# Gated cross-attention with a feed-forward block: the last tiles' probabilities turned by VectorE instead of TensorE

## The chip, the cores and the metric

One core of one Trainium2 chip. The metric is the device time of one execution in microseconds (us), lower is better; it is the median of the runs shown. Engines: PE is TensorE, DVE VectorE, ACT ScalarE, POOL GpSimd, SP the engine whose queue issues the DMAs.

## What is computed

```
x   = x + tanh(g_xattn) * attention(layernorm(x), ctx, mask)      # x: 4 x 256 x 256, ctx: 4 x 1601 x 256
x   = x + tanh(g_ffn)   * ffn(layernorm(x))
attention(h, c, m): s = where(m, h @ c.T / 16, -1e30); softmax(s) @ c     # keys and values are both ctx
ffn(h): (gelu(f8(h) @ f8(Wg)) * (f8(h) @ f8(Wl))) -> f8 @ f8(Wo)         # 256 -> 2 x 1024 -> 256
```

## The kernel before

The 1024 query rows are eight tiles j of 128, two to each batch (b = j // 2). A batch has 1601 keys: twelve tiles t of 128 in three groups g = 0, 1, 2 of four, and a tail of 65 (g = 3). Float32 products are made of two parts, high and low, of which the small-by-small one is left out: ACT writes the high part (a rounded copy) and DVE the low part (the difference).

Each engine goes through a list of steps written out by hand (`SP_ORDER`, `ACT_ORDER`, `DVE_ORDER`, `POOL_ORDER`, `PE_ORDER`), in that order and no other; semaphores counted from these lists tie the engines together. The letters:

- **C, X, T, N** are fills: PE transposes something into one of three PSUM banks (`ring`), ACT copies the high part out, DVE the low part, which frees the bank. C is context of batch 0 and the tails of all, X the centred queries, N the normed rows ahead of the feed-forward block. **T j:g** turns the probabilities of tile j: four transposes of 128x128 from `sp` (line 734), high part line 479, low part line 601. A fill's bank follows from its place in the list.
- **D b:g** turns context of batches 1 to 3 (`BLOCKED`): it is loaded by 32x32 blocks into `cb` (b steps on SP, four DMAs each, line 356), and DVE turns it with one 32x32 block transpose of 128x1024 (line 608).
- **S j:c** scores, on PE (lines 747 to 752), c = 0, 1 full chunks of 512 keys, c = 2, 3 smaller ones. **M j:h** on DVE adds the mask's bias, takes the maximum and writes `sp` (line 618); **P** is the row's bound (line 626); **E** on ACT is the exponential over the row of `sp` (line 514).
- **R b:g, Z b:g** on ACT and POOL split the context for weighing. c steps on SP load it. **V j:g** weighs it with the turned probabilities (lines 769 and 773): eight matmuls with the high part, four with the low one.
- **O, A, U** on DVE close a tile (factor, sum, statistics), **Q** on POOL and **L** on ACT norm it.
- **H i** are the sixteen steps of the feed-forward block's first layer (line 793), **Y j** the projections (line 809), **W, I** round the weights on ACT, DVE and POOL (w steps on SP load them), **B b** on ACT turns the mask into the bias (lines 502 to 508), **K** centres the queries, **J** spreads the gates.

`sp` holds two tiles' rows of probabilities, by j % 2. `mask_max(j)` waits until the transposes of tile j - 2 have read it (`turned_by`). In batch 0 key 12p + t lies in partition p of tile t (contiguous for the load); in the others key 128t + p does. The tail of the row is 65 keys in either case.

Of the kernel before, what the change touches and what calls it, by code (L numbers as in the profile page):

```python
# [5 lines left out]
def gated_cross_attention_ffn(  # L6
# [66 lines left out]
    def steps(text):  # L73
# [4 lines left out]
        c2:3 b3:1 c2:0 c2:1 b3:0 c2:2 w2 b3:2 m3 c3:0 c3:3 w3 c3:1 c3:2 w4 w5 o0 o2 o1 o3 o5 o4 o6 o7""")
    ACT_ORDER = steps("""
        R0:1 K0 R0:3 C0:6 C0:2 C0:3 R0:0 X0 C0:1 J C0:0 K1 C0:5 C0:4 B0 K2 X1 R0:2 X2 D1:1 E0 D1:0 T0:2 T0:0  # L80
        T0:1 R1:0 E1 D1:2 T0:3 B1 W0 T1:3 T1:0 C1:6 K3 T1:2 D2:1 R1:1 R1:3 T1:1 E2 X3 D2:0 T2:0 R1:2 T2:1
        T2:3 T2:2 D2:2 W1 B2 C2:6 E3 L0 K4 T3:0 T3:2 R2:0 E4 T3:3 D3:1 X4 T3:1 D3:0 R2:3 T4:2 W2 R2:2 T4:3
        T4:1 T4:0 R2:1 E5 D3:2 B3 C3:6 T5:2 L1 T5:1 T5:0 T5:3 R3:0 R3:1 W3 E6 R3:2 N0 T6:2 L3 L2 T6:1 R3:3
        E7 T6:0 N1 W4 H0 T6:3 T7:0 T7:1 T7:2 T7:3 H1 H2 W5 L5 L4 L6 H3 N2 H4 L7 H5 H6 N3 H7 H8 H9 H10 H11
        H12 H13 H14 H15""")
    DVE_ORDER = steps("""
        G0 C0:6 C0:2 C0:3 G1 X0 C0:1 C0:0 C0:4 C0:5 G2 M0:0 X1 D1:1 M0:1 P0 X2 D1:0 M1:0 M1:1 O0 T0:0 P1
        T0:1 D1:2 T0:2 T0:3 G3 M2:0 W0 C1:6 O1 T1:3 T1:0 D2:1 A0 M2:1 U0 T1:2 P2 M3:0 D2:0 X3 T1:1 T2:0 A1
        D2:2 T2:3 T2:1 T2:2 M3:1 P3 O2 W1 C2:6 M4:0 G4 U1 M4:1 T3:2 T3:0 P4 O3 D3:1 A2 T3:3 D3:0 X4 T3:1
        M5:0 M5:1 T4:2 W2 T4:3 P5 A3 D3:2 O4 T4:0 U2 T4:1 U3 O5 C3:6 T5:2 M6:0 T5:1 M6:1 A4 T5:3 P6 T5:0 U4  # L90
        W3 M7:1 M7:0 T6:2 P7 T6:1 A5 T6:0 O6 W4 O7 H0 T6:3 T7:0 A6 T7:1 T7:2 U5 H1 T7:3 U6 H2 W5 A7 U7 H3 H4
        H5 H6 H7 H8 H9 Y0 H10 H11 H12 H13 H14 Y1 H15 Y2 Y3 Y4 Y5 Y6 Y7""")
    POOL_ORDER = steps("""
        Z0:3 F0 Z0:1 Z0:0 F1 Z0:2 D1:1 D1:0 Z1:0 D1:2 F2 F3 I0 D2:1 Z1:3 Z1:1 D2:0 Z1:2 Q0 D2:2 I1 F4 Q1
        Z2:0 D3:1 Z2:3 D3:0 Z2:2 Z2:1 D3:2 I2 Q3 Z3:0 Q2 Z3:1 I3 Z3:2 Z3:3 I4 Q5 Q4 Q6 Q7 I5""")
    PE_ORDER = steps("""
        C0:6 C0:2 C0:3 X0 C0:1 J C0:0 C0:5 C0:4 S0:1 S0:0 X1 S0:3 S0:2 X2 S1:0 S1:1 S1:3 S1:2 T0:0 T0:1 T0:2
        S2:1 V0:0 S2:0 T0:3 V0:1 V0:2 T1:3 V0:3 T1:0 S2:2 C1:6 S3:0 S3:1 T1:2 S2:3 X3 T1:1 V1:3 S3:3 V1:2
        V1:0 T2:0 S3:2 V1:1 T2:3 T2:1 T2:2 S4:1 V2:0 S4:0 V2:3 C2:6 V2:1 V2:2 S4:2 T3:2 T3:0 T3:3 S4:3 S5:0
        S5:3 T3:1 S5:2 X4 S5:1 V3:3 V3:2 T4:2 V3:1 V3:0 T4:3 T4:1 T4:0 S6:0 S6:1 V4:2 C3:6 V4:3 T5:2 T5:1  # L100
        V4:1 V4:0 T5:3 T5:0 S6:3 S6:2 N0 S7:0 S7:2 V5:2 S7:3 S7:1 T6:2 V5:3 V5:1 T6:1 V5:0 T6:0 N1 T6:3 V6:1
        V6:0 H0 T7:0 T7:2 V6:2 V6:3 T7:1 H1 H2 T7:3 V7:1 V7:2 V7:0 V7:3 N2 H3 H4 H5 H6 N3 H7 H8 H9 H10 Y0
        H11 H12 H13 H14 H15 Y1 Y2 Y3 Y4 Y5 Y6 Y7""")
# [757 lines left out]
```

## Time and profile before

| | |
|---|---|
| median of 3 runs | 124.03 us (123.87 to 124.36) |
| the profiled execution's own time | 124.17 us |
| its span, first to last instruction | 122.4 us |
| busy: PE, DVE, ACT, POOL | 117.3, 91.9, 90.6, 94.3 us |
| DMA moved | 17.51 MB, 143 GB/s on average |
| granted TensorE clock | full (2.4 GHz) throughout |

The page shows each engine's busy time. Matmuls are pipelined and their ends modelled, so the time that a group of them costs is read from its start to the next group's start. The chain of waits follows back from the last instruction what each one waited for; an engine that fills this chain sets the time.

### The profile page before, as it was taken

How to read it: one execution, taken by the hardware profiler on the slowest of the kernel's cores; microseconds unless marked ns; L12 is line 12 of the kernel's file. 1: busy time of each engine (PE TensorE's matmuls, PEld its weight loads, DVE VectorE, ACT ScalarE, POOL GpSimd, SP SyncE). 2: the span in 40 equal slices, each digit the busy share in tenths (PEclk: the TensorE clock that was granted, in tenths of full speed). 3: DMA queues.
4: the chain of work that ended last, by engine and by line, in shares of the span. 5: the costliest groups of instructions: out<-in, count | busy, mean ns of one | idle time of the engine just before them, and what ended most of it. 6: DMA issues, size and time to landing. Idle time of an engine off the chain costs nothing.

```text
span 122.4 us, 2482 instructions
## 1 busy us (share of the span) xinstructions
PE 117.3 (96%) x824; PEld 101.2 (83%) x824; DVE 91.9 (75%) x210; ACT 90.6 (74%) x138; POOL 94.3 (77%) x71
## 2 busy tenths in 40 slices
...
GB/s 96 330 312 193 180 240 143 255 239 206 221 238 230 236 208 296 198 311 157 34 185 162 0 202 141 101 78 0 0 161 11 8 0 0 0 0 43 0 168 140
DMA packets 28969, 17.51 MB, mean 143 GB/s; under 512 B 19608, under 2 KB 28060, under 8 KB 28956
## 3 DMA queue, kind: packets, MB, share of 16 engines
...
q8 instruction: 7, 0.11, 0.5%
q14 instruction: 6, 0.05, 0.2%
...
HBM read 16.29 MB, written 1.05 MB: 142 GB/s over the span
## 4 chain that ended last, share of the span: by engine, by line
PE 88%; DMA 5%; ACT 2%; SPq 1%; DVE 1%; issue 0%
PE pv L769 20%; PE ring L734 12%; PE pv L773 10%; PE scores L747 10%; PE scores L751 10%; PE scores L752 10%; PE scores L793 9%; PE ring L809 6%; DMA cn<-in_ctx_dram 5%; PE pv L793 1%; PE ring L793 1%; ACT chl_a L494 1%; PE ring L732 1%; DVE cTl_a L601 1%; ACT gate L542 0%; ACT x2T L528 0%
## 5 line engine op out<-in xcount | busy, mean ns | idle before, releaser
L479 ACT ACTIVATE pT_hi<-ring 128x512 fp32r<-128x512 f32 (+1 forms) x32 | 15.5, 513 | 11.6 <-PE ring L734 11.5
L601 DVE TENSOR_TENSOR pT_lo<-ring,pT_hi 128x512 fp32r<-128x512 f32 (+1 forms) x32 | 18.1, 580 | 5.2 <-ACT pT_hi L479 5.1
L421 POOL TENSOR_TENSOR chl_a<-cn,chl_a 128x1024 fp32r<-128x1024 f32 x8 | 19.2, 2404 | 1.1 <-ACT chl_a L494 1.1
L618 DVE CUSTOM_DVE_ANT_0 sp<-scores,bias 128x1024 f32<-128x1024 f32 (+1 forms) x16 | 15.6, 981 | 5.3 <-PE scores L752 4.6
L421 POOL TENSOR_TENSOR chl_b<-cn,chl_b 65x256 fp32r<-65x256 f32 (+1 forms) x8 | 13.3, 1661 | 7.3 <-ACT chl_b L494 7.2
L769 PE MATMUL pv<-chl_a,pT_hi 128*128 128x256 f32 x128 | 18.4, 286 | 0.0
L769 PEld LDWEIGHTS pv<-chl_a,pT_hi 128*128 128x128 f32 x128 | 16.4, 189 | 0.6 <-issue 0.3
L734 PE MATMUL ring<-ident,sp 128*128 128x128 f32 (+1 forms) x104 | 14.8, 272 | 0.0
L514 ACT ACTIVATE sp<-sp,nb,sc 128x1601 f32<-128x1601 f32 x8 | 13.8, 1726 | 1.3 <-DVE nb L626 1.1
L436 POOL TENSOR_TENSOR wq<-ws,wg 128x1024 bf16<-128x1024 f32 x6 | 14.3, 2390 | 0.5
L429 POOL TENSOR_TENSOR cTl_a<-cr,cTh_a 128x1024 fp32r<-128x1024 f32 x6 | 14.4, 2401 | 0.1
L435 POOL TENSOR_TENSOR ws<-ws,wg 128x1024 f32<-128x1024 f32 x6 | 14.3, 2388 | 0.1
L751 PE MATMUL scores<-cTl_a,xT_hi 128*128 128x512 f32 x32 | 12.6, 395 | 0.0
L752 PE MATMUL scores<-cTh_a,xT_lo 128*128 128x512 f32 x32 | 12.6, 395 | 0.0
L734 PEld LDWEIGHTS ring<-ident,sp 128*128 128x128 f32 (+1 forms) x104 | 12.1, 140 | 0.6
L769 PE MATMUL pv<-chl_b,pT_hi 128*128 128x256 f32 (+1 forms) x80 | 12.4, 286 | 0.0
L793 PE MATMUL scores<-x2T,wq 128*128 128x512 fp8e4 x48 | 11.5, 379 | 0.1
L608 DVE STREAM_TRANSPOSE cr<-cb 128x1024 f32<-128x1024 f32 x9 | 11.1, 1234 | 0.0
L769 PEld LDWEIGHTS pv<-chl_b,pT_hi 128*128 128x128 f32 (+1 forms) x80 | 10.9, 190 | 0.3
L747 PE MATMUL scores<-cTh_a,xT_hi 128*128 128x512 f32 x32 | 10.7, 416 | 0.0
L773 PE MATMUL pv<-chl_a,pT_lo 128*128 128x256 f32 x64 | 10.2, 280 | 0.0
L651 DVE TENSOR_TENSOR act<-scores,gate 128x512 fp8e4<-128x512 f32 x12 | 8.2, 689 | 2.0 <-ACT gate L542 2.0
...
## 6 DMA issues: line engine op xcount, KB each, us to landing
...
```

What stands on the lines that cost most here:

```text
L421: nc.gpsimd.tensor_tensor(chl(b, g)[0:parts, :, D:2 * D], cn[0:parts, t0:t1, :], chl(b, g)[0:parts, :, 0:D].bitcast(f32), ALU.subtract).th ...
L429: nc.gpsimd.tensor_tensor(cT(b, g, False), cr[:, slot, :, :], cT(b, g, True).bitcast(f32), ALU.subtract).then_inc(d_lo, 1)
L479: nc.scalar.activation(dst, bank_view(f, size), ACT.Copy, scale=-FOLD if f[0] == "X" else 1.0).then_inc(hi_ready, 1)
L601: nc.vector.tensor_tensor(dst, bank_view(f, size), hi.bitcast(f32), ALU.subtract).then_inc(freed, 1)
L618: nc.vector.tensor_tensor_reduce(out=sp[:, j % 2, cols], in0=banks[:, at_col:at_col + cols.stop - cols.start], in1=bias[:, b % 2, cols], s ...
L734: last = nc.tensor.transpose(dst, src, ident[0:parts, 0:parts])
L747: nc.tensor.matmul(dst, xT_hi[:, b % 2, q, k, :], hi[:, k, :], start=(k == 0), stop=False)
L751: nc.tensor.matmul(dst, xT_hi[:, b % 2, q, k, :], lo[:, k, :], start=False, stop=False)
L752: last = nc.tensor.matmul(dst, xT_lo[:, b % 2, q, k, :], hi[:, k, :], start=False, stop=(k == KD - 1))
L769: nc.tensor.matmul(pv[:, 0:D], pT_hi[0:parts, t, :], ctx[0:parts, t - t0, D * part:D * (part + 1)], start=(g == first and t == t0 and part ...
L773: last = nc.tensor.matmul(pv[:, 0:D], pT_lo[0:parts, t, :], ctx[0:parts, t - t0, 0:D], start=False, stop=(g == last_g and t == t1 - 1))
L793: last = nc.tensor.matmul(banks[part], w1[:, part, k, P * (i % HT):P * (i % HT + 1)], x2T[:, k, tokens], start=(k == 0), stop=(k == KD - 1))
```

## The change

The nine fills T 5:0 to 7:2 leave PE. After E of tiles 5, 6 and 7, sixteen DMAs on SP (step p, `move_p`) copy the row of probabilities inside SBUF: 32 queries by 384 keys each, so that keys of partition block i lie in partitions 32i to 32i + 31. The destination `pb` is the memory of `cb`, after all D. DVE then turns one group at a time (step B on DVE, `turn_p`) with a 32x32 block transpose of 128x512, whose source steps by twelve elements, straight into the ring's bank. ACT and DVE take high and low part from there as before. The tails (g = 3) stay on PE.

So that a partition block's keys are one contiguous run, batches 2 and 3 (`PT_KEYS`) use keys 12p + t, too: their context is loaded in longer runs, and the transposes of tile 4, which stay on PE, load columns twelve elements apart. `mask_max` of tile 7 waits on PE only for the tail of tile 5; B of tile 5 stands ahead of it on DVE. All five lists are redrawn.

```diff
+    MOVED = (5, 6, 7)
+    PT_KEYS = (2, 3)
...
     SP_ORDER = steps("""
-        c0:1 x0 c0:3 c0:0 x1 c0:2 m0 x2 b1:1 b1:0 c1:0 b1:2 m1 x3 w0 c1:3 b2:1 c1:1 b2:0 c1:2 b2:2 w1 m2
-        c2:3 b3:1 c2:0 c2:1 b3:0 c2:2 w2 b3:2 m3 c3:0 c3:3 w3 c3:1 c3:2 w4 w5 o0 o2 o1 o3 o5 o4 o6 o7""")
+        c0:1 x0 c0:3 c0:0 x1 w0 c0:2 m0 x2 b1:1 b1:0 c1:0 c1:3 b1:2 x3 w1 m1 m2 b2:1 c1:1 b2:0 w2 c1:2 b2:2
+        c2:3 b3:1 c2:1 b3:0 c2:0 b3:2 w3 c3:1 c2:2 m3 c3:3 w4 p5 c3:0 p6 c3:2 p7 w5 o3 o0 o1 o2 o5 o4 o6 o7""")
     ACT_ORDER = steps("""
-        R0:1 K0 R0:3 C0:6 C0:2 C0:3 R0:0 X0 C0:1 J C0:0 K1 C0:5 C0:4 B0 K2 X1 R0:2 X2 D1:1 E0 D1:0 T0:2 T0:0
+        R0:1 K0 R0:3 C0:3 X0 C0:2 R0:0 C0:1 C0:0 C0:6 W0 K1 C0:5 C0:4 B0 K2 X1 J R0:2 X2 E0 D1:1 T0:2 R1:0
...
+        D3:2 T4:0 T4:3 R3:1 C3:6 B3 R2:2 W3 N0 T5:3 T4:2 E6 L2 T5:1 T5:0 R3:0 L3 T5:2 W4 E7 N1 T6:0 R3:3
+        R3:2 T6:3 T6:1 H0 T6:2 H1 T7:3 T7:2 T7:0 H2 L5 H3 T7:1 L4 W5 N2 L6 H4 L7 H5 N3 H6 H7 H8 H9 H10 H11
     DVE_ORDER = steps("""
...
-        M5:0 M5:1 T4:2 W2 T4:3 P5 A3 D3:2 O4 T4:0 U2 T4:1 U3 O5 C3:6 T5:2 M6:0 T5:1 M6:1 A4 T5:3 P6 T5:0 U4
-        W3 M7:1 M7:0 T6:2 P7 T6:1 A5 T6:0 O6 W4 O7 H0 T6:3 T7:0 A6 T7:1 T7:2 U5 H1 T7:3 U6 H2 W5 A7 U7 H3 H4
+        M5:0 M5:1 P5 X4 T4:1 O4 O3 O5 T4:3 T4:0 A3 C3:6 U2 U3 M6:0 M6:1 P6 T5:3 W3 T4:2 B5:1 O6 B5:2 B5:0
+        T5:1 A4 T5:0 M7:1 M7:0 P7 T5:2 W4 B6:0 U4 A5 B6:1 T6:0 T6:3 B6:2 T6:1 O7 H0 T6:2 U5 H1 T7:3 A6 B7:2
+        B7:0 T7:2 T7:0 B7:1 U6 T7:1 H2 A7 U7 H3 W5 H4 H5 H6 H7 H8 H9 H10 H11 H12 Y0 H13 H14 Y1 H15 Y2 Y3 Y4
     POOL_ORDER = steps("""
...
+        Q1 I2 Z2:3 D3:0 F4 D3:2 Z2:0 Z2:2 Q3 Q2 I3 Z3:1 Z3:0 Z3:3 Z3:2 Q5 I4 Q4 Q6 Q7 I5""")
     PE_ORDER = steps("""
-        C0:6 C0:2 C0:3 X0 C0:1 J C0:0 C0:5 C0:4 S0:1 S0:0 X1 S0:3 S0:2 X2 S1:0 S1:1 S1:3 S1:2 T0:0 T0:1 T0:2
+        C0:3 X0 C0:2 C0:1 C0:0 C0:6 S0:1 C0:5 C0:4 S0:0 J S0:2 S0:3 X1 X2 S1:1 S1:0 S1:3 T0:2 T0:0 T0:1 S1:2
...
-        S5:3 T3:1 S5:2 X4 S5:1 V3:3 V3:2 T4:2 V3:1 V3:0 T4:3 T4:1 T4:0 S6:0 S6:1 V4:2 C3:6 V4:3 T5:2 T5:1
-        V4:1 V4:0 T5:3 T5:0 S6:3 S6:2 N0 S7:0 S7:2 V5:2 S7:3 S7:1 T6:2 V5:3 V5:1 T6:1 V5:0 T6:0 N1 T6:3 V6:1
-        V6:0 H0 T7:0 T7:2 V6:2 V6:3 T7:1 H1 H2 T7:3 V7:1 V7:2 V7:0 V7:3 N2 H3 H4 H5 H6 N3 H7 H8 H9 H10 Y0
+        V3:3 S5:1 S5:3 S5:0 X4 V3:1 S5:2 T4:1 V3:0 V3:2 T4:3 T4:0 S6:0 C3:6 S6:1 V4:3 N0 T4:2 S6:2 T5:3 S6:3
+        V4:1 S7:3 T5:1 S7:2 V4:0 T5:0 T5:2 V4:2 S7:0 S7:1 V5:0 N1 T6:0 V5:1 V5:3 V5:2 T6:3 T6:1 H0 H1 T6:2
+        V6:0 V6:3 V6:1 T7:3 T7:2 V6:2 H2 T7:0 H3 V7:3 T7:1 V7:2 V7:0 V7:1 N2 H4 H5 H6 N3 H7 H8 H9 H10 H11
+        H12 Y0 H13 H14 H15 Y1 Y2 Y3 Y4 Y5 Y6 Y7""")
...
+    pe_fill = counted([s for s in PE_ORDER if not (s[0] == "T" and s[1] in MOVED and s[2] < NG - 1)], "XCTN")
+    slot = {s: n for n, s in enumerate(fills)}
...
+        pb = cb[:, :, :, :].rearrange("p a b c -> p (a b c)").rearrange("p (s m c) -> p s m c", s=2, m=P // Q)
...
-                rows = ctx_2048[b, 0:NF * P, :].rearrange("(t p) d -> p t d" if b in BLOCKED else "(p t) d -> p t d", t=NF)
+                rows = ctx_2048[b, 0:NF * P, :].rearrange("(t p) d -> p t d" if b in BLOCKED and b not in PT_KEYS else "(p t) d -> p t d", t=NF)
...
+            def move_p(j):
+                sp_eng.wait_ge(exp_ready, act_e[("E", j)])
+                sp_eng.wait_ge(turned, len(turns))
+                if j - 2 in MOVED:
+                    sp_eng.wait_ge(p_turned, max(dve_b[("B", j - 2, g)] for g in range(NG - 1)))
+                run = NF * Q
+                for i in range(P // Q):
+                    for m in range(P // Q):
+                        sp_eng.dma_start(pb[Q * i:Q * (i + 1), j % 2, m, :],
+                                         sp[Q * m:Q * (m + 1), j % 2, run * i:run * (i + 1)]).then_inc(p_in[MOVED.index(j)], 16)
...
+            def turn_p(j, g):
+                f = ("T", j, g)
+                n = slot[f]
+                before = fills[n - RING]
+                if before[0] == "N":
+                    dve.wait_ge(n_freed, act_n[before])
+                else:
+                    dve.wait_ge(freed, dve_lo[before])
+                dve.wait_ge(p_in[MOVED.index(j)], 16 * (P // Q) ** 2)
+                src = pb[:, j % 2, :, :].rearrange("p m (k t) -> p t m k", t=NF)[:, GT * g:GT * (g + 1), :, :]
+                dst = ring[n % RING][:, :].rearrange("p (t m k) -> p t m k", t=GT, m=P // Q)
+                nc.vector.transpose(dst, src).then_inc(p_turned, 1)
...
+                    if g < NG - 1 and j // QT in BLOCKED and j // QT in PT_KEYS:
+                        rows = sp[:, j % 2, 0:NF * P].rearrange("p (k t) -> p t k", t=NF)
+                        cols = [rows[:, t, :] for t in range(t0, t1)]
```

## Rows read from the trace of the kernel before

**Rows 1.** The page: busy us (share) x instructions; shares of the ending chain.

```profile
PE 117.3 (96%) x824; PEld 101.2 (83%) x824; DVE 91.9 (75%) x210; ACT 90.6 (74%) x138; POOL 94.3 (77%) x71
...
PE 88%; DMA 5%; ACT 2%; SPq 1%; DVE 1%; issue 0%
```

**Rows 2.** The chain that ended last, in time order: start us, us, what.

```profile
79.87 0.27 PE scores L747 x2
...
80.67 0.46 PE scores L747 x2
...
82.07 0.44 PE ring L734 x4
82.50 0.24 PE pv L769 x2
82.86 0.95 PE pv L769 x8
...
84.28 0.44 PE ring L734 x4
...
89.90 0.88 PE scores L793 x4
```

**Rows 3.** DVE's timeline, 60 to 70 us: start, us, engine, line, operation, out<-in.

```profile
60.84 1.21 DVE L618 CUSTOM_DVE_ANT_0 sp<-scores,bias 128x1024 f32<-128x1024 f32 x1
...
61.98 0.75 DVE L618 CUSTOM_DVE_ANT_0 sp<-scores,bias 128x577 f32<-128x577 f32 x1
...
62.66 0.69 DVE L601 TENSOR_TENSOR pT_lo<-ring,pT_hi 128x512 fp32r<-128x512 f32 x1
63.27 2.07 DVE L647 TENSOR_SCALAR wg<-wg 128x1024 f32<-128x1024 f32 x1
65.26 0.28 DVE L601 TENSOR_TENSOR pT_lo<-ring,pT_hi 65x128 fp32r<-65x128 f32 x1
65.46 0.26 DVE L626 TENSOR_SCALAR nb<-mx,nsc 128x1 f32<-128x1 f32 x1
65.64 0.47 DVE L642 SCALAR_TENSOR_TENSOR xs<-pv,fo,xs 128x256 f32<-128x256 f32 x1
66.03 1.23 DVE L608 STREAM_TRANSPOSE cr<-cb 128x1024 f32<-128x1024 f32 x1
67.19 0.17 DVE L630 TENSOR_SCALAR vl<-mx 128x1 f32<-128x1 f32 x1
...
67.78 0.68 DVE L601 TENSOR_TENSOR pT_lo<-ring,pT_hi 128x512 fp32r<-128x512 f32 x1
68.38 0.42 DVE L583 BATCH_NORM_STATS2 st<-xs 128x6 f32<-128x256 f32 x1
...
69.12 0.68 DVE L601 TENSOR_TENSOR pT_lo<-ring,pT_hi 128x512 fp32r<-128x512 f32 x1
```

**Rows 4.** ACT's groups by line and shape: xcount | busy us, mean ns | idle before.

```profile
L514 ACT ACTIVATE sp<-sp,nb,sc 128x1601 f32<-128x1601 f32 x8 | 13.8, 1726 | 1.3 <-DVE nb L626 1.1 <-issue 0.2
...
L536 ACT ACTIVATE wg<-ws 128x1024 f32<-128x1024 f32 x6 | 6.3, 1056 | 0.6 <-POOL wq L436 0.4
...
L502 ACT ACTIVATE bias<-mrow,neg 128x1601 bf16<-128x1601 uint8 x3 | 4.9, 1627 | 0.0
...
L505 ACT ACTIVATE bias<-mrow,neg 128x1536 bf16<-128x1536 uint8 x1 | 2.4, 2380 | 0.0
```

**Rows 5.** Weight loads by tile: count, ns min/median/max, first and last start.

```profile
L734 PEld LDWEIGHTS ring<-ident,act x16: 138/198/209, 6.8 to 57.4; 128*128 128x128 f32 x16
...
L734 PEld LDWEIGHTS ring<-ident,sp x104: 135/140/150, 20.3 to 95.3; 128*128 128x128 f32 x96, 128*65 128x65 f32 x8
```

**Rows 6.** SP: timeline at 70 us; issues of `cb`; landing of the stores.

```profile
70.00 0.93 SPq L348 DMA_DIRECT2D cn<-in_ctx_dram  x2
...
L356 SPq DMA_DIRECT2D cb<-in_ctx_dram x36: 347/613/2529, 4.6 to 52.2; - x36
...
DMA to landing us min/median/max: 1.7/1.9/3.1
```

More of the change, by code:

```diff
@@ L85, in gated_cross_attention_ffn @@
+        T0:1 D1:0 T0:0 T0:3 E1 D1:2 W1 C1:6 T1:3 B1 T1:0 T1:1 K3 B2 R1:3 T1:2 R1:1 D2:1 E2 D2:0 X3 W2 T2:3
+        T2:0 T2:1 R1:2 E3 T2:2 C2:6 D2:2 R2:1 D3:1 T3:3 T3:0 R2:0 T3:2 T3:1 K4 R2:3 D3:0 E4 L0 X4 L1 T4:1 E5
+        D3:2 T4:0 T4:3 R3:1 C3:6 B3 R2:2 W3 N0 T5:3 T4:2 E6 L2 T5:1 T5:0 R3:0 L3 T5:2 W4 E7 N1 T6:0 R3:3
+        R3:2 T6:3 T6:1 H0 T6:2 H1 T7:3 T7:2 T7:0 H2 L5 H3 T7:1 L4 W5 N2 L6 H4 L7 H5 N3 H6 H7 H8 H9 H10 H11
         H12 H13 H14 H15""")
     DVE_ORDER = steps("""
-        G0 C0:6 C0:2 C0:3 G1 X0 C0:1 C0:0 C0:4 C0:5 G2 M0:0 X1 D1:1 M0:1 P0 X2 D1:0 M1:0 M1:1 O0 T0:0 P1
@@ L88, in gated_cross_attention_ffn @@
-        T0:1 D1:2 T0:2 T0:3 G3 M2:0 W0 C1:6 O1 T1:3 T1:0 D2:1 A0 M2:1 U0 T1:2 P2 M3:0 D2:0 X3 T1:1 T2:0 A1
-        D2:2 T2:3 T2:1 T2:2 M3:1 P3 O2 W1 C2:6 M4:0 G4 U1 M4:1 T3:2 T3:0 P4 O3 D3:1 A2 T3:3 D3:0 X4 T3:1
-        M5:0 M5:1 T4:2 W2 T4:3 P5 A3 D3:2 O4 T4:0 U2 T4:1 U3 O5 C3:6 T5:2 M6:0 T5:1 M6:1 A4 T5:3 P6 T5:0 U4
-        W3 M7:1 M7:0 T6:2 P7 T6:1 A5 T6:0 O6 W4 O7 H0 T6:3 T7:0 A6 T7:1 T7:2 U5 H1 T7:3 U6 H2 W5 A7 U7 H3 H4
-        H5 H6 H7 H8 H9 Y0 H10 H11 H12 H13 H14 Y1 H15 Y2 Y3 Y4 Y5 Y6 Y7""")
+        G0 C0:3 X0 C0:2 G1 C0:1 C0:0 C0:6 W0 C0:4 C0:5 G2 M0:0 X1 M0:1 P0 X2 D1:1 D1:0 M1:0 T0:2 M1:1 T0:1
@@ new lines, in gated_cross_attention_ffn @@
+        O0 P1 T0:0 T0:3 D1:2 G3 O1 C1:6 T1:3 W1 A0 M2:0 T1:1 U0 T1:0 D2:1 M2:1 P2 T1:2 D2:0 A1 O2 X3 M3:0
+        T2:3 M3:1 T2:1 P3 T2:0 D2:2 G4 T2:2 D3:1 C2:6 U1 A2 M4:0 T3:3 M4:1 W2 P4 D3:0 T3:0 D3:2 T3:1 T3:2
+        M5:0 M5:1 P5 X4 T4:1 O4 O3 O5 T4:3 T4:0 A3 C3:6 U2 U3 M6:0 M6:1 P6 T5:3 W3 T4:2 B5:1 O6 B5:2 B5:0
+        T5:1 A4 T5:0 M7:1 M7:0 P7 T5:2 W4 B6:0 U4 A5 B6:1 T6:0 T6:3 B6:2 T6:1 O7 H0 T6:2 U5 H1 T7:3 A6 B7:2
+        B7:0 T7:2 T7:0 B7:1 U6 T7:1 H2 A7 U7 H3 W5 H4 H5 H6 H7 H8 H9 H10 H11 H12 Y0 H13 H14 Y1 H15 Y2 Y3 Y4
@@ L93, in gated_cross_attention_ffn @@
+        Y5 Y6 Y7""")
     POOL_ORDER = steps("""
[L94 to L95 removed]
+        Z0:1 F0 Z0:0 Z0:3 I0 F2 Z0:2 D1:1 F1 Z1:0 D1:0 D1:2 I1 Z1:3 D2:1 Z1:1 F3 D2:0 Q0 Z1:2 D2:2 D3:1 Z2:1
+        Q1 I2 Z2:3 D3:0 F4 D3:2 Z2:0 Z2:2 Q3 Q2 I3 Z3:1 Z3:0 Z3:3 Z3:2 Q5 I4 Q4 Q6 Q7 I5""")
     PE_ORDER = steps("""
[L97 removed]
@@ L103, in gated_cross_attention_ffn @@
-        H11 H12 H13 H14 H15 Y1 Y2 Y3 Y4 Y5 Y6 Y7""")
+        C0:3 X0 C0:2 C0:1 C0:0 C0:6 S0:1 C0:5 C0:4 S0:0 J S0:2 S0:3 X1 X2 S1:1 S1:0 S1:3 T0:2 T0:0 T0:1 S1:2
+        V0:2 T0:3 S2:1 V0:1 V0:0 V0:3 T1:3 C1:6 S2:0 T1:1 T1:0 T1:2 S2:2 V1:3 S2:3 V1:1 V1:0 S3:1 V1:2 X3
+        S3:3 S3:0 T2:3 T2:1 T2:0 S3:2 S4:1 V2:1 T2:2 C2:6 S4:0 V2:0 V2:2 T3:3 V2:3 S4:3 T3:0 S4:2 T3:2 T3:1
+        V3:3 S5:1 S5:3 S5:0 X4 V3:1 S5:2 T4:1 V3:0 V3:2 T4:3 T4:0 S6:0 C3:6 S6:1 V4:3 N0 T4:2 S6:2 T5:3 S6:3
+        V4:1 S7:3 T5:1 S7:2 V4:0 T5:0 T5:2 V4:2 S7:0 S7:1 V5:0 N1 T6:0 V5:1 V5:3 V5:2 T6:3 T6:1 H0 H1 T6:2
@@ L120, in gated_cross_attention_ffn @@
     fills = [s for s in PE_ORDER if s[0] in "XCTN"]
+    slot = {s: n for n, s in enumerate(fills)}
+    dve_b = counted(DVE_ORDER, "B")
     turns = [s for s in DVE_ORDER if s[0] == "D"]
@@ L135, in turned_by @@
     def turned_by(j):
-        return max(pe_fill[("T", j, g)] for g in range(NG))
+        return max(pe_fill[("T", j, g)] for g in range(NG) if ("T", j, g) in pe_fill)
     with ExitStack() as stack:
@@ L217, in gated_cross_attention_ffn @@
         w_in = [sem("w_in0"), sem("w_in1")]
+        p_in = [sem(f"p_in{j}") for j in MOVED]
+        p_turned = sem("p_turned")
         pad_zero = sem("pad_zero")
@@ L292, in bank_view @@
         def bank_view(f, size):
-            v = ring[(pe_fill[f] - 1) % RING][0:size[0], 0:size[1]]
+            v = ring[slot[f] % RING][0:size[0], 0:size[1]]
             return v.rearrange("p (k n) -> p k n", k=KD) if f[0] == "C" and f[2] == KD * (NG - 1) else v
```

27 lines of the change are left out of this document (14 added, 13 removed).

## Prediction

> **What bounds the kernel now.** I read the page's busy line first: TensorE (PE) is busy for 117.3 of 122.4 us, VectorE (DVE), ScalarE (ACT) and GpSimd (POOL) each for about three quarters [rows 1]. A busy PE need not be a full one, so the chain of waits in order of time comes next: 88% of it is PE [rows 1], from the first scores to the projections it runs from one PE group straight into the next, and seven pieces of it give PE's prices, start to start [rows 2]: a fill of four transposes 0.44 us, half a score group 0.80, a full one 1.40 (80.67 to 82.07), the tail of a weighing 0.36 (82.50 to 82.86), a full weighing group V 1.42 (82.86 to 84.28), one H step 0.88. So PE work taken away is time gained, as long as no other engine is late for PE. The engine that must not be late is DVE; a stretch of its timeline in which it never idles gives its prices, again start to start [rows 3]: first half of a mask-and-maximum 1.14, second half 0.68, row bound P 0.18, low part of a T fill 0.60, of a tail 0.20, W 1.99, A 0.39, context turn D 1.16, O 0.59, U 0.74.
>
> **What is removed.** Nine fills (tiles j = 5, 6, 7, groups 0 to 2) of four transposes leave PE: 9 x 0.44 = **3.96 us** off the path [rows 2]. Their low and high parts on DVE and ACT stay, since the ring slots stay.
>
> **What is added to DVE.** Nine turns B of 128x512, reading elements 48 bytes apart and writing the ring's bank. No row shows that form. The nearest are the context turn D, 1.16 for twice the elements, which already reads 8 bytes apart, and the low part of the same shape, 0.60 [rows 3]: the lower end is b = 0.60. A gain is excluded, because B is an added instruction. The only row for a wide step is ACT's mask conversion: batch 0's, with a step of 12 bytes, takes 2380 ns for 1536 elements (1.55 ns each), the contiguous one 1627 ns for 1601 (1.02 ns) [rows 4], 1.52 times as much. The upper end is the price of a whole D, 1.16, twice an element's time. I take 0.60 x 1.52 = **0.91**, as that row is nearest in kind.
>
> Whether it shows is decided by two sums over one stretch, from the last score of tile 6 (S6:3) to the low part of V7:1. PE has there, in the new order: 11 full V (15.6), three tails (1.1), two half and two full score groups of tile 7 (4.4), H0 to H3 (3.5), N1 and two tail fills (an estimate of 0.4, by transposes), and V7:1's first eight matmuls (the 0.95 of the row at 82.86): **26.0 us**. DVE must by then have done: M6:1 0.68, M7 1.82, P6 and P7 0.36, three tails 0.6, W3 and W4 2 x 1.99, ten low parts 6.0, H0 and H1 1.2 (priced as low parts, same shape), O6 and O7 1.18, A4 to A6 1.17, U4 to U6 2.22: **19.2 us plus 9 b**. The sums are equal at b = 0.755. At 0.91 DVE needs 27.4 and PE waits **1.4 us**; at 0.60 DVE has 1.4 to spare; at 1.16 PE waits 3.6. The two W carry an error of their own: beside an idle POOL a W can only be shorter than 1.99, so this sum errs upwards.
>
> **What changes for the transposes that stay on PE.** Tile 4's twelve now load their operand with a step of 48 bytes. The trace's weight loads show a step: `act` has contiguous ones (the least, 138 ns) and ones 8 bytes apart (median 198), while all of `sp`, contiguous, lie at 140 [rows 5]. Lower end 0 (hidden beside the matmul before, and no reason for a gain), upper end 0.11 each, the whole price of a transpose again. I take 0.05, near the 58 ns that the records differ by: 12 x 0.05 = **0.6 us**, all on PE.
>
> **The start.** W0 (ACT 1.06 [rows 4]) now stands ahead of C0:5, C0:4 and the mask conversion B0 on ACT, and M0:0, for which the second query tile's scores wait, needs B0. The tanh and the order of the first fills give part of it back, and S0:1 can start before C0:4 and C0:5. Between 0 and 1.06 I take **0.3**. The load of w0 is also ahead of c0:2 on SP; the ACT order asks for c0:2 only after W0, which covers it.
>
> **The copies.** Sixteen DMAs of 48 KB per tile, each an issue on SP. In a quiet stretch two issues take 0.93 us, 0.465 each; under the loads of the first half the median issue is 0.613; a store of 128 KB lands after 1.9 (1.7 to 3.1) [rows 6]. With the last score of tile 5 at zero, E5 ends near 3.1 (second half of M5 0.68, P5 0.18, T4:1's high part ahead of it, E 1.73 [rows 4], hand-overs), so p5 lands at 3.2 + 15 x 0.465 + 1.9 = 12.1. B5:1 is wanted when DVE is through T4:2: PE reaches the end of S6:3 at 10.15 (three T4 fills 1.9, V3:0 and V3:2 2.84, tile 6's scores 4.4, V4:3 0.36, and 0.65 for N0, C3:6 and two tail fills by transposes, an estimate), and M6:1, P6, the tail, W3 and T4:2 make 13.8. Spare 1.7. DVE then reaches the end of P7 at 20.7, E7 ends at 22.65, p7 lands at 31.6, and B7:2 is wanted at 32.3: spare 0.7. So in the forecast the copies cost nothing; the work that hides them is W4, U4, B6, O7, H0, U5 and H1 on DVE, and each late microsecond of p7 beyond 0.7 goes into the end. While DVE waits for p5 in its order, T5, A4 and M7 stand behind it, so E7 and p7 would be late too.
>
> SP's queue: c3:0, p6, c3:2, p7 and w5 stand behind p5. c3:0 is issued near 10.6 and ACT wants it (R3:0) near 18; c3:2 near 20.5 after p6, wanted near 25: if it lands late, ACT holds T6:3 and T6:1 and POOL holds Z3:2, up to 1.0 us, which I leave to the range. w5 lands long before W5, and POOL's last rounding ends before Y0, which now comes after H12. Batches 2 and 3 load the same bytes in longer runs: zero, off the path.
>
> **The tail.** H3 now precedes V7, so H4 follows N2 at once and waits for A7 on DVE (behind H2): 0.39 plus the hand-over, **0.4**.
>
> **Sum.** -3.96 + 1.4 + 0.6 + 0.3 + 0.4 = -1.26 on the profiled execution's 124.17 us: 122.9. That execution is 0.14 above the median of the runs, 124.03, so **122.8**.
>
> **A rule against it.** D's 1.16 for 1024 elements 8 bytes apart is the pace of the contiguous 1.14 of M's first half [rows 3], while the weight loads already lose at 8 bytes [rows 5]. The Trainium skill, SBUF — State Buffer, section on Door 1 (the port swizzle), says that SBUF is read in lines of 16 bytes and that two hits per line are needed for full bandwidth. By it 8 bytes are free and 48 bytes cost on every element; D agrees, the weight loads do not, and no row shows 48 bytes. Its outcome is the second rival below.
>
> **Rivals.**
> *No price for the step.* b = 0.60 and nothing at tile 4: -3.96 + 0.3 + 0.4 = -3.3, **120.8**. For it: D pays nothing for 8 bytes. Against: both other rows with a step pay.
> *The step halves the read.* b = 1.16 and 0.11 for each of the twelve transposes: -3.96 + 3.6 + 1.3 + 0.3 + 0.4 = +1.6, **125.7**, slower. It decides on DVE between S6:3 and V7:1: the sum turns positive from b near 0.97 if tile 4 pays 1.3, near 1.05 if it pays 0.6. Against: ACT's ratio at 12 bytes is 1.52.
> *The queue.* If an issue costs the 0.613 of the loaded stretches, p7 is late by 1.5 and p5 by 0.5: +2.0, **124.8**, slower. From 0.59 us per issue on, the change loses. Against: few loads remain in flight by then; the quiet 0.465 [rows 6]. A landing at 3.1 instead of 1.9 alone costs 0.5.
> *It does less than it says.* If PE keeps the nine fills, nothing is gained and the copies are in vain; the count of transposes from `sp`, 104 now [rows 5], would not fall to 68. The diff leaves no room for it, and it gets no chance.
>
> **How the numbers follow.** Forecast 0.33, no price 0.32, halved read 0.20, queue 0.15. The range from 120.6 to 125.9 takes in all centres and leaves out the far ends (a late c3:2 on top of a halved read, copies that land as late as loads). The forecast's own range is 121.8 to 124.2. About 0.5% (0.6 us) is what a measurement of this kernel can tell from no change. Below 123.4: all of "no price" and 0.22 of the forecast, 0.54; between 123.4 and 124.65: 0.14; above: 0.32.
>
> **What would show it.** In the changed kernel's profile: 68 transposes from `sp`; the mean of the nine B (0.60, 0.91 or 1.16 start to start); weight loads of tile 4 against 140 ns; idle PE ahead of V6 and V7, put down to DVE (B late) or to DMA (p late); issues of the copies against 0.465, landing against 1.9; scores of tile 1 against before for the start. I am wrong if PE stays full to the end (no price), if the waits name the copies (queue), or if PE idles in the first half, where I left the redrawn orders at zero because PE's own work there is the same.

## The result: 130.5 us against 124.19, and the profile after

| | median us | span of the profiled execution | of that: before S1 starts | S1 to the end of V7 | from there to the end |
|---|---|---|---|---|---|
| before | 124.19 (123.87 to 124.47) | 122.4 | 15.92 | 85.18 | 21.30 |
| after | 130.50 (129.86 to 131.92) | 128.9 | 16.61 | 90.45 | 21.84 |

The ratio is 1.0486 (1.0443 to 1.053): the change makes the kernel slower by 4.9%, 6.3 us by the medians. A ratio leaves out the executions that lie more than 1.5% above the fastest of their kernel, and two profiles are of such an execution: that of after (131.92 us, its span 128.9 against 128.1 to 128.7 in the others) and that of the bounce with one store (129.44 us, its ratio made from 125.16 and 125.38).

The last three columns cut the span at two points that every version has: the first matmul of query tile 1's scores, and the end of the last weighing. Before has three H steps ahead of the second point and after has four, so one step of 0.87 is counted from the third column into the second for before (84.31 + 0.87, 22.17 - 0.87). The start lost 0.7, the tail 0.5. The middle lost 5.3 although nine fills of 0.44, 3.96 in all, had left it: 9.2 us of new loss lie between S1 and V7.

The page after; the lines that answer to [rows 1], with TensorE's granted clock in 40 slices, the row of the turns and that of the copies:

```profile
PE 119.0 (92%) x788; PEld 101.0 (78%) x788; DVE 99.2 (77%) x219; ACT 90.5 (70%) x138; POOL 93.6 (73%) x71
...
PEclk9999999999999999999999999999856999999999
...
PE 55%; SPq 16%; DVE 11%; ACT 8%; issue 6%; DMA 1%; DVEq 0%; ACTq 0%
...
L647 DVE STREAM_TRANSPOSE ring<-cb 128x512 f32<-128x512 f32 x9 | 9.7, 1096 | 5.8 <-DMA cb<-sp 5.8
...
cb<-sp SPq DMA_DIRECT2D x48, 48.0 KB, 2.0
```

The chain was 88% PE and 1% SPq; now SP's queue holds 16% of it. PE has 788 matmuls instead of 824, so the nine fills of four did leave it. VectorE sat 5.8 us waiting for copies that land only 2.0 us after their issue. So the copies are not slow to land, they are issued late. SP's timeline after, from the end of E5 (start us, us, engine, line, operation, out<-in, count):

```profile
65.03 10.98 SPq L375 DMA_DIRECT2D cb<-sp  x16
76.06 0.58 SPq L357 DMA_DIRECT2D cn<-in_ctx_dram  x1
76.74 10.78 SPq L375 DMA_DIRECT2D cb<-sp  x16
87.56 0.59 SPq L357 DMA_DIRECT2D cn<-in_ctx_dram  x1
88.26 10.01 SPq L375 DMA_DIRECT2D cb<-sp  x16
98.32 0.58 SPq L392 DMA_DIRECT2D ws<-in_L_ffn_w_linear_dram  x1
```

The three trains stand nose to tail from 65.0 to 98.3. Sixteen issues take 10.0 to 11.0 us, 0.63 to 0.69 each. And ACT's timeline after shows when each tile's exponentials (E5, E6, E7) were there to be copied:

```profile
63.19 1.73 ACT L539 ACTIVATE sp<-sp,nb,sc 128x1601 f32<-128x1601 f32 x1
...
73.02 1.73 ACT L539 ACTIVATE sp<-sp,nb,sc 128x1601 f32<-128x1601 f32 x1 [0.68 <-DVE nb L664]
...
85.01 1.73 ACT L539 ACTIVATE sp<-sp,nb,sc 128x1601 f32<-128x1601 f32 x1 [0.30 <-DVE nb L664]
```

E6 is done at 74.75, but SP is still issuing p5 until 76.0 and p6's first copy goes out at 76.74. What that does downstream is in VectorE's timeline (first and last turns of each tile) and in PE's (in brackets the idle time ahead and what ended it):

```profile
77.42 1.14 DVE L647 STREAM_TRANSPOSE ring<-cb 128x512 f32<-128x512 f32 x1 [2.95 <-DMA cb<-sp]
...
79.07 2.08 DVE L647 STREAM_TRANSPOSE ring<-cb 128x512 f32<-128x512 f32 x2
...
88.94 1.08 DVE L647 STREAM_TRANSPOSE ring<-cb 128x512 f32<-128x512 f32 x1 [2.83 <-DMA cb<-sp]
...
100.21 2.05 DVE L647 STREAM_TRANSPOSE ring<-cb 128x512 f32<-128x512 f32 x2
```

```profile
82.17 1.21 PE L813 MATMUL pv<-chl_a,pT_hi 128*128 128x256 f32 x8 [1.78 <-DVE xs L680]
...
91.19 1.21 PE L813 MATMUL pv<-chl_a,pT_hi 128*128 128x256 f32 x8 [1.89 <-DVE xs L680]
...
94.46 1.91 PE L813 MATMUL pv<-chl_a,pT_hi 128*128 128x256 f32 x8
...
102.12 1.19 PE L813 MATMUL pv<-chl_b,pT_hi 128*128 128x256 f32 x8 [0.33 <-ACT pT_hi L504]
```

PE ran out of work at 80.4, with all scores done, and waits ahead of V5, V6 and V7. The eight matmuls at 94.46 take 1.91 us instead of 1.2; the windows after (stretch us, length, busy time and matmuls of PE, then the other engines, granted clock, DMA share, GB/s) show why:

```profile
87.00:90.00 3.00, 2.30 (x12) 0.90 (x11) 1.05 (x2) 0.31 (x1) 0.00 (x0) 1.00 0.55 111
90.00:93.00 3.00, 1.42 (x9) 1.22 (x10) 2.66 (x7) 1.57 (x3) 0.73 (x1) 0.89 0.68 205
93.00:96.00 3.00, 3.00 (x15) 3.00 (x16) 2.35 (x7) 2.97 (x6) 2.39 (x1) 0.50 0.34 80
96.00:99.00 3.00, 3.00 (x16) 3.00 (x16) 2.73 (x8) 1.18 (x3) 0.81 (x3) 0.50 0.30 71
```

After two stretches in which PE was busy for 2.3 and 1.4 of 3 us, the granted clock fell to 0.50, from 2.4 to 1.2 GHz, for 6.8 us. That looks like 3.4 us lost, but the next thing PE needs, p7, was issued until 98.3 and lands near 99.7 (its last issue begins at 97.7, and a copy lands 2.0 later). Tile 7's first turn starts at 100.21, behind A6, which waited for PE's weighing:

```profile
99.80 0.48 DVE L680 SCALAR_TENSOR_TENSOR xs<-pv,fo,xs 128x256 f32<-128x256 f32 x1 [1.00 <-PE pv L817]
```

So the half clock held that turn by some 0.5 us, and at full clock PE would have waited for p7 instead: another execution of the same kernel, with the granted clock at 1.0 throughout, has a span of 128.2, only 0.7 less.

### The profile page after: what moved, and what is told of

Read it like the earlier page. It is cut to its first block, busy times and chain, and to the rows that moved or that the text cites. A ratio compares the mean times of both kernels' runs of the same rounds, so it can differ in the third digit from the quotient of the medians.

```text
span 128.9 us, 2471 instructions
## 1 busy us (share of the span) xinstructions
PE 119.0 (92%) x788; PEld 101.0 (78%) x788; DVE 99.2 (77%) x219; ACT 90.5 (70%) x138; POOL 93.6 (73%) x71
## 4 chain that ended last, share of the span: by engine, by line
PE 55%; SPq 16%; DVE 11%; ACT 8%; issue 6%; DMA 1%; DVEq 0%; ACTq 0%
SPq L375 15%; PE pv L813 11%; PE pv L817 6%; PE ring L778 6%; PE scores L837 6%; PE ring L853 5%; PE scores L791 5%; PE scores L796 5%; PE scores L795 5%; DVE ring L647 4%; PE pv L864 4%; DVE sp L656 2%; DVE pT_lo L626 2%; ACT bias L530 2%; ACT cTh_a L504 2%
## 5 line engine op out<-in xcount | busy, mean ns | idle before, releaser
L504 ACT ACTIVATE pT_hi<-ring 128x512 fp32r<-128x512 f32 (+1 forms) x32 | 15.6, 513 | 15.9 <-DVE ring L647 11.6
L813 PE MATMUL pv<-chl_a,pT_hi 128*128 128x256 f32 x128 | 19.0, 293 | 4.0 <-DVE xs L680 3.7
L813 PEld LDWEIGHTS pv<-chl_a,pT_hi 128*128 128x128 f32 x128 | 17.3, 198 | 5.4 <-DVE xs L680 4.6
L443 POOL TENSOR_TENSOR chl_b<-cn,chl_b 65x256 fp32r<-65x256 f32 (+1 forms) x8 | 12.8, 1601 | 7.7 <-ACT chl_b L519 7.5
L656 DVE CUSTOM_DVE_ANT_0 sp<-scores,bias 128x1024 f32<-128x1024 f32 (+1 forms) x16 | 15.6, 982 | 2.3 <-PE scores L796 1.5
L647 DVE STREAM_TRANSPOSE ring<-cb 128x512 f32<-128x512 f32 x9 | 9.7, 1096 | 5.8 <-DMA cb<-sp 5.8
L813 PE MATMUL pv<-chl_b,pT_hi 128*128 128x256 f32 (+1 forms) x80 | 13.7, 305 | 0.3 <-ACT pT_hi L504 0.3
L813 PEld LDWEIGHTS pv<-chl_b,pT_hi 128*128 128x128 f32 (+1 forms) x80 | 11.8, 206 | 0.8 <-issue 0.5
L817 PE MATMUL pv<-chl_a,pT_lo 128*128 128x256 f32 x64 | 11.3, 301 | 0.4 <-DVE pT_lo L626 0.4
L633 DVE STREAM_TRANSPOSE cr<-cb 128x1024 f32<-128x1024 f32 x9 | 11.0, 1229 | 0.0
L778 PE MATMUL ring<-ident,sp 128*128 128x128 f32 (+1 forms) x68 | 10.2, 278 | 0.0
L817 PEld LDWEIGHTS pv<-chl_a,pT_lo 128*128 128x128 f32 x64 | 9.5, 206 | 0.8 <-DVE pT_lo L626 0.8
```

The source lines that it names most:

```text
L443: nc.gpsimd.tensor_tensor(chl(b, g)[0:parts, :, D:2 * D], cn[0:parts, t0:t1, :], chl(b, g)[0:parts, :, 0:D].bitcast(f32), ALU.subtract).th ...
L504: nc.scalar.activation(dst, bank_view(f, size), ACT.Copy, scale=-FOLD if f[0] == "X" else 1.0).then_inc(hi_ready, 1)
L656: nc.vector.tensor_tensor_reduce(out=sp[:, j % 2, cols], in0=banks[:, at_col:at_col + cols.stop - cols.start], in1=bias[:, b % 2, cols], s ...
L778: last = nc.tensor.transpose(dst, src, ident[0:parts, 0:parts])
L813: nc.tensor.matmul(pv[:, 0:D], pT_hi[0:parts, t, :], ctx[0:parts, t - t0, D * part:D * (part + 1)], start=(g == first and t == t0 and part ...
L817: last = nc.tensor.matmul(pv[:, 0:D], pT_lo[0:parts, t, :], ctx[0:parts, t - t0, 0:D], start=False, stop=(g == last_g and t == t1 - 1))
```

## Experiments

**Theory Q (queue):** sixteen issues a tile are longer than the time between two E, so p6 and p7 start late. **Rival S (step):** VectorE's turn, reading 48 bytes apart, holds PE. **Third:** the redrawn orders cost by themselves. **Fourth:** the bytes that are moved, and not the issues, take the time; four copies in place of sixteen change both, and only the runs through DRAM at the end tell them apart.

### Queue or step

Four of the sixteen copies, with the wait in `turn_p` lowered to match:

```diff
-                    for m in range(P // Q):
+                    for m in (i,):
```

> Edit: each p step issues 4 of its 16 copies (i == m), so twelve of sixteen blocks of each moved tile's probabilities are not copied; all else as in the changed kernel. Theory Q (the issues on SP's queue, 0.63 us each and one tile behind the other, hold VectorE and so TensorE): the queue is then free, DVE needs 16.6 + 9 x 1.00 = 25.6 us against PE's 26.0, PE stays full, and the time is 124.2 - 3.96 + 0.7 (later start) + 0.25 (step in tile 4's loads) + 0.4 (H4 behind A7) = 121.6 (120.8 to 123). Theory S (the turns, 1.0 us each instead of 0.6, are what is late): still 127 or more. Theory R (the redrawn orders as such): 128 or more.

Measured: 123.67 us, ratio 0.9954 (0.9923 to 0.9986). The middle stretch is 83.14 instead of 90.45. SP's timeline of this run, and below it PE's largest wait (total us, times, longest):

```profile
64.75 3.28 SPq L375 DMA_DIRECT2D cb<-sp  x4
...
74.57 2.84 SPq L375 DMA_DIRECT2D cb<-sp  x4
...
83.69 2.41 SPq L375 DMA_DIRECT2D cb<-sp  x4
```

```profile
PE pv L813 <- ACT pT_hi L504: 1.2, 2, 0.9
```

Each train now starts when its E is done. The first turns of tiles 5, 6 and 7 start at 74.1, 82.9 and 92.6; with sixteen copies they started 3.3, 6.0 and 7.6 later, so the lateness adds up from tile to tile. Fewer copies give back 6.8 us of the median, more than the whole loss. The time stays 2.1 above the expectation: 1.2 are the wait shown, and 0.5 lie outside the span (121.3).

All sixteen copies, but the turn reads its source contiguously:

```diff
-  src = pb[:, j % 2, :, :].rearrange("p m (k t) -> p t m k", t=NF)[...]
+  src = pb[:, j % 2, :, :].rearrange("p m (t k) -> p t m k", t=NF)[...]
```

> Edit: B reads its source contiguously instead of every twelfth element, so the keys of tiles 5 to 7 are turned in the wrong order; all copies are made. Theory Q: the copies land no earlier, the time stays within 1 us of the changed kernel (129.3 to 130.6). Theory S: nine turns lose 0.4 us each on the path: 126 to 127. Either way this run gives the price of the step: the mean of B falls from 1096 ns to about 700.

Measured: 129.99 us, ratio 1.0474 (1.0409 to 1.0539). The turn's row by tile (ns least, median, largest) and VectorE's wait:

```profile
L647 DVE STREAM_TRANSPOSE ring<-cb x9: 682/715/726, 77.4 to 102.1; 128x512 f32<-128x512 f32 x9
```

```profile
DVE ring L647 <- DMA cb<-sp: 6.1, 2, 3.1
```

The turn falls from 1104 to 715 ns, 3.5 us for nine, and the time falls by 0.5, within the spread of the runs: VectorE only waits longer for the copies. The step is not what holds this kernel.

Both edits together:

> Edit: both of the edits before (four copies of sixteen, contiguous turns). Theory Q: as with four copies alone, at most 0.7 lower: 120.9 to 121.6. Theory S together with Q (each holds part of it): clearly below four copies alone, by 2 us or more. It also stands for the case that the prediction called no price for the step: 120.8.

Measured: 122.43 us, ratio 0.9872 (0.9814 to 0.9931). With the queue free the step is worth 123.67 - 122.43 = 1.2 us. The middle stretch is 81.96, 3.2 us under before's 85.18: of the nine fills' 3.96, 3.2 come back when no copy and no turn holds PE there.

Twelve of the sixteen copies (`for m in [v for v in range(P // Q) if v != (i + 1) % 4]`), to ask whether lateness grows with every issue or only past a point:

> Edit: 12 of 16 copies for each moved tile (a quarter of the blocks is left out). Theory Q with a threshold: 12 x 0.635 + 2.0 = 9.6 us after E, and VectorE asks for p5 9.4 us after E5, so the copies just hide: 123.7 (123.3 to 124.8), as with four copies. If each copy costs the same (the queue or the transport as a load on everything): on the line between four and sixteen, 128.

Measured: 125.93 us, ratio 1.0169 (1.0102 to 1.0236), between the two. SP's timeline:

```profile
64.80 8.78 SPq L375 DMA_DIRECT2D cb<-sp  x12
73.63 0.58 SPq L357 DMA_DIRECT2D cn<-in_ctx_dram  x1
74.63 7.51 SPq L375 DMA_DIRECT2D cb<-sp  x12
...
84.48 7.48 SPq L375 DMA_DIRECT2D cb<-sp  x12
```

A train of 7.5 to 8.8 us fits between two E (9.8 apart here), so next to nothing is carried over to the next tile. VectorE waits for copies once, 0.76 us for p5's. p7's copies are there by 93.3, and tile 7's first turn starts at 94.58 without waiting for them. The middle stretch is 85.08 all the same, 1.9 longer than with four copies, and by PE's timelines all of it arises at V6. What stands ahead of tile 6's first turn on VectorE is W4, the work on a weight block that is priced at 1.99 in the prediction; here it is, first with four copies, then with twelve:

```profile
82.26 0.72 DVE L685 TENSOR_SCALAR wg<-wg 128x1024 f32<-128x1024 f32 x1
...
83.05 2.35 DVE L685 TENSOR_SCALAR wg<-wg 128x1024 f32<-128x1024 f32 x1
```

W4 takes 1.6 us longer, as it starts beside another instruction of GpSimd (see the last section). So the run speaks for a threshold: most of its distance from four copies is W4, which no run here moves. At sixteen the train and the context load behind it, 11.7 us, are longer than the gap between two E: lateness adds up over the tiles.

### The orders and the keys

Before with the new keys alone (batches 2 and 3 loaded and read as 12p+t; orders, fills and engines as before):

> Edit to the kernel before: only the 12p+t keys of batches 2 and 3 (longer context runs, and the transposes of tiles 4 to 7, all on PE, load columns twelve apart); orders and transposes as before. A fill of four with the step takes some 0.08 us more (tile 4's in the changed kernel), so 12 x 0.08: 124.1 + 1.0 = 125.1 (124.4 to 125.7). If the step costs what the prediction took as its upper end, 0.44 a fill: 129. The distance to the run with no tile moved (127.7) is what the redrawn orders cost.

Measured: 124.78 us, ratio 1.0073 (1.0043 to 1.0103), as expected. Forty-eight transposes with a strided operand cost 0.8 us, 0.017 each.

After with nothing moved: the same keys, the redrawn orders, all fills on PE (`MOVED = ()`, the p and B steps dropped from the orders):

> Edit: no tile is moved (no p, no B; the nine fills are PE transposes again, at their places in the redrawn order, all with step 12); the redrawn orders and the 12p+t keys stay. Theory Q: 124.2 + 0.7 (start) + 12 fills with a step at 0.08 each, 1.0, + 0.4 = 126.3 (125.3 to 127.3). Theory R: 128 or more, most of what the changed kernel lost.

Measured: 127.74 us (126.27 to 128.41), ratio 1.0234 (1.0137 to 1.0331). Against the run above it lost 3 us by the medians, 2 by the ratios, to orders that were drawn for moved tiles. PE's timeline of this run at the start, and of the one with the keys alone: the fill and the first scores of tile 1.

```profile
16.47 0.71 PE L781 MATMUL ring<-ident,act 128*128 128x128 f32 x4 [0.20 <-ACT act L490]
16.97 0.73 PE L794 MATMUL scores<-cTh_a,xT_hi 128*128 128x512 f32 x2
```

```profile
15.23 0.63 PE L739 MATMUL ring<-ident,act 128*128 128x128 f32 x4
15.62 0.71 PE L752 MATMUL scores<-cTh_a,xT_hi 128*128 128x512 f32 x2
```

By stretches: start 16.97 against 15.62; S1 to V7 85.97 against 85.09 + 0.87 = 85.96; the rest 22.96 against 21.32. So the redrawn middle costs nothing, the start 1.35 and the tail 1.6 in this execution. Of the tail 0.41 is H4's wait for A7 as forecast, and 1.1 are no matter of the orders: one output store's issue took 1.42 us and held up the three behind it. SP's eight stores in this run, and in after:

```profile
119.17 4.96 SPq L399 DMA_DIRECT2D out_dram<-xs  x8
...
123.29 3.83 SPq L396 DMA_DIRECT2D out_dram<-xs  x8
```

In after, with the same orders, the tail is 21.84, and it is 21.84 with four copies, too. So the redrawn orders cost after 0.7 at the start and 0.5 in the tail.

The output stores back in the order 0 to 7 instead of 3 0 1 2 5 4 6 7, still with nothing moved:

> Nothing moved, keys 12p+t, redrawn orders, only the output stores in the order 0 to 7 instead of 3 0 1 2 5 4 6 7, so that the first two no longer stand behind tile 3's. If the last landing is late because eight stores are issued within 5 us at the end: 127.0 us; if the last store's own landing sets the end whatever went before: 127.7 as before.

Measured: 126.72 us (125.79 to 126.94), ratio 1.0198 (1.016 to 1.0236). The tail stretch falls from 22.96 to 22.27, but that is not the store order: one store's issue took 1.22 us here, too, and in the next two runs, also with the order 0 to 7, the tail is 21.81, against 21.84 in after with the order 3 0 1 2 5 4 6 7. The order of the stores is worth nothing that these traces show. The two ranges overlap as well.

The old start as well (W0 and its load behind the first tile, W1 and W2 later to make room), with nothing moved, and the same with tiles 5 to 7 moved by four stores and four loads, as described below:

> Nothing moved (all fills on PE, no copies), keys 12p+t, redrawn orders, but with the old start and the output stores in the order 0 to 7. The same edit without copies: 127.7 - 1.35 - 0.7 = 125.7 us (125.2 to 126.4) if start and stores are what the redrawn orders cost over the 124.8 of the old orders with the new keys; about 127.7 if the cost lies in the middle of the kernel.

> The kernel with four stores and four loads, and in addition the start of the work in the order of the kernel before (W0 and its load back behind the first tile's work, w1, w2, W1, W2 and their rounding later to make room) and the output stores in the order 0 to 7. If the redrawn start costs 1.35 us (S1 starts at 16.97 with nothing moved, 15.62 with the old start) and the store order 0.7 (last product to end of span 3.3 against 2.6), this lies 2 us under the other: 122.3 us (121.8 to 123.3), faster than the kernel before. Rival: VectorE and GpSimd used the start's idle time for W0 and its rounding, and pay it back in the middle or between the turns: 124 or more.

Measured: 137.16 us, ratio 1.1057 (1.1026 to 1.1088), and 136.34, ratio 1.0997 (1.0953 to 1.1042). S1 does start at 15.91 and 15.98, as in before, but ACT's and PE's waits in the first of the two name a new cause:

```profile
ACT wg L564 <- POOL wq L461: 11.7, 3, 9.7
```

```profile
PE ring L781 <- DVE pT_lo L629: 5.8, 1, 5.8
```

I had put a later W ahead of tile work in ACT's order while GpSimd's rounding of the W before it was still queued behind its other work; ACT stood for 9.7 us and PE behind it. So S1 starts at 15.6 to 16.0 in the old order and at 16.3 to 17.1 in the new one over all runs, but a cheaper start for the moved kernel is not shown: these two runs lost far more elsewhere.

### Fewer issues

One store of the tile to DRAM and four loads from there, in place of sixteen copies:

```diff
+  sp_eng.dma_start(away[j % 2], sp[:, j % 2, 0:NF * P]).then_inc(p_out, 16)
+  sp_eng.wait_ge(p_out, 16 * (MOVED.index(j) + 1))
   for i in range(P // Q):
-      for m in range(P // Q): ...
+      sp_eng.dma_start(pb[Q * i:Q * (i + 1), j % 2, :, :], src[i])
```

> Edit: the same blocks by way of DRAM: one store of 786 KB for each moved tile, a wait for it, four loads of 196 KB. Five issues instead of sixteen, but two landings one after the other. Theory Q: 5 x 0.45 of issue, landings near 4.5 and 5 us: 9.5 to 10.5 us after E, SP free in between: 124.0 (123.3 to 125.5). If what is late is the time to land and not the issues: no better than the changed kernel, 129 or more.

Measured: 127.41 us (125.16 to 130.12), ratio 1.0104 (1.0036 to 1.0173). SP's timeline for tile 5:

```profile
65.07 0.33 SPq L374 DMA_DIRECT2D away<-sp  x1
70.75 1.75 SPq L378 DMA_DIRECT2D cb<-away  x4
```

The queue is nearly empty, but the store's landing (5.7 us) and the loads stand one behind the other: tile 5's first turn waits until 76.7, hardly earlier than 77.4. Still the run lies some 4.7 us below after by the ratios, although it moves every byte twice. Its stores for tiles 6 and 7 go out right behind E6 and E7 (74.90 and 86.18), and the first turns start at 86.09 and 97.74 instead of 88.94 and 100.21. So it is the issues on the queue that cost, and not the bytes.

Store and loads cut into four pairs, so that each load waits for its own quarter only:

> The probabilities leave through a buffer in DRAM as in the run with one store and four loads, but the store is split in four, by the 384 columns that one load needs, and each load waits for its own store only: eight issues a tile instead of sixteen copies. Queue theory: the bounce with one store had its last block ready 11.6 us after the issue of the store (65.07 to 76.7), of which 5.7 was the store's landing; overlapping the two should bring a tile below 10 us, near the 12-copy train's 9.5, and PE then waits little for VectorE's ring turn: 124.3 us, between the 123.7 of the run with four copies and the 125.3 of the undisturbed bounce. Rival: the bytes limit, not the issues (twice 786 KB per tile through 16 engines), then the overlap changes nothing: 125.3 or more.

Measured: 125.79 us (125.28 to 126.98), ratio 1.0136 (1.0106 to 1.0166), 4.7 us below after by the medians. The intervals of this ratio and of the bounce's overlap, so the two are not told apart; they are the best here that move the tiles and do the whole computation, and neither is faster than before. SP's timeline for tile 5:

```profile
65.45 1.89 SPq L376 DMA_DIRECT2D away<-sp  x4
68.14 3.37 SPq L381 DMA_DIRECT2D cb<-away  x4
```

The first turn starts at 75.15, 9.7 us after the first store, and VectorE waits 0.24 for copies in the whole run. Yet the middle stretch is 85.12, the same as before's 85.18 and 2.0 longer than with four copies. As with twelve copies, all of the 2.0 arises at V6, behind W4. VectorE's W4, and PE's wait that follows:

```profile
83.18 2.92 DVE L690 TENSOR_SCALAR wg<-wg 128x1024 f32<-128x1024 f32 x1
```

```profile
PE pv L818 <- DVE xs L685: 0.7, 1, 0.7
```

W4 takes 2.92 us where it took 0.72 with four copies. So by the traces it is not the path through DRAM that takes back what the fills gave, but a W that met GpSimd's work; no run here moves it. The 1.5 us above the expectation are this and a late start (17.05 against 16.34 with four copies).

Twelve copies on SP and four on ACT's queue, right behind each E:

> Edit: all sixteen copies, twelve issued on SP and four on ACT's queue right behind E. Theory Q: SP's train is as short as with twelve copies, ACT pays about 4 x 0.55 us for each moved tile ahead of its T high parts, partly idle time: 124.5 (123.7 to 126.5). If the transport is the limit: as the changed kernel, 130.

Measured: 133.17 us, ratio 1.0723 (1.0643 to 1.0802), slower than after. ACT's timeline behind E5:

```profile
65.52 3.42 ACTq L550 DMA_DIRECT2D cb<-sp  x4
69.04 1.06 ACT L510 ACTIVATE cTh_b<-cr 128x1024 fp32r<-128x1024 f32 x1 [3.56 <-issue]
```

Four issues hold ACT for 2.7 to 3.4 us per tile, and its own work, which PE waits for, stands behind them: ahead of H0 PE waits 2.8 us. An issue takes about the same time on either queue (0.616 in the median on ACT's); SP is only the engine with nothing else to do.

## Why the prediction failed, by its own steps

**The step that failed is "in the forecast the copies cost nothing".** The term was put at 0; measured, it is 7.3 us of the middle stretch (90.45 with sixteen copies, 83.14 with four). Three things in it were wrong.
- *The price of an issue.* 0.465 came from two context loads in a quiet stretch [rows 6]. The copies' issues took 0.591 in the median and 0.63 to 0.69 start to start. That few loads remain in flight did not make them cheap, and the long train did not make them dear: with four copies a tile the median is 0.588. With 0.686 a train is 10.98 us, not 7.4.
- *p6 was never checked.* The working put p5 and p7 against their turns, each as if SP were free when its E ends. A train is a use of the queue over 11 us, and E comes every 9.1 to 9.8 us (trains at 64.75, 74.57 and 83.69 in the run with four copies). The working itself has E5 at 3.1 and E7 at 22.65, 9.8 for each. At the queue rival's own 0.613 a train and the context load behind it make 10.4, longer than that, so the comparison was to be had.
- *The queue rival had the right mechanism at the wrong size:* +2.0 worked out from p5 late by 0.5 and p7 by 1.5. With the measured 0.686 the same working gives p5 late by 1.6 and p7 by 2.6, 4.2 in all; that the rest of the 7.3 is p6 behind p5 and p7 behind p6 fits SP's timeline (p6 goes out 2.0 after E6, p7 1.5 after E7), but no run splits it.

The Trainium skill, DMA: Bandwidth & Descriptors, section Rules for kernel authors, says to merge many small transfers and that below 64 KB one pays mostly overhead; these 48 KB copies agree, with 0.6 us of issue and 2.0 to land for each. The Trainium skill, DMA: Bandwidth & Descriptors, section Issuing engines are not separate DMA queues, says that starting DMAs from several engines only saves the sequencer's time, which it calls usually small beside the transfer; here each copy's issue takes 0.59 of the 2.0 us until it lands, sixteen in a train make 11, and the measurement decides.

**What held.** With the queue out of the way, the middle came out as worked out: -3.96 + 1.4 + 0.6 = -1.96 forecast, 83.14 - 85.18 = -2.04 with four copies. That the two agree so closely is luck in part, as its terms were off against each other:
- *The turn, b = 0.91:* two in a row take 1.99 (79.07 to 81.06), 1.00 each, inside the bounds; 0.61 without the step.
- *Turns in PE's way, 1.4:* 1.2, from the runs with four copies, strided and dense. W3 and W4, priced 1.99 each as their upper end, took 0.82 and 0.72 in that stretch, which paid for the dearer turns. That was luck, too: 1.99 is no upper end, as W4 took 2.35 with twelve copies and 2.92 with the four pairs, and the middle then came to 85.1.
- *Tile 4's transposes, 0.6:* 0.017 each, so 0.2 for twelve.
- *The start, 0.3:* 0.4 to 1.2 (S1 at 16.34 to 17.11 where tiles are moved and the start is new, 15.92 before). What I gave back to the early S0:1 was not there: with nothing moved, M0:0 ends at 16.83 behind the mask conversion, which stands behind W0, and S1 starts at 16.97.
- *The tail, 0.4:* 0.5 after, 0.41 of it H4's wait.
- *Nine fills, 3.96:* 3.2 to be had in the middle (81.96 against 85.18), with tile 4's 0.2 in it; the other 0.5 is not explained.

**The rivals.** "No price for the step" (120.8) and "the step halves the read" (125.7) both missed. The measured step is 1104 / 715 = 1.54 times, close to ACT's 1.52 [rows 4], though that is another engine and a step of 12 bytes. The factor of two was the rival's own. The Trainium skill, SBUF — State Buffer, section Door 1, says that two hits per 16-byte line are needed for full bandwidth: the trace agrees that a step of 48 bytes costs, 1.54 times here.

With four copies the time is 0.9 us above the forecast of 122.8. Of this 0.5 lie outside the profiled executions' spans (123.57 - 121.3 = 2.3, against 124.17 - 122.4 = 1.8 before); no run here explains them.
